# Down products of two row tiles in one bank, in the feed-forward part of a two-layer kernel

### What is the reference?

```python
def _matmul_lora(x, w, a, b, scale=1.0):
    out = jnp.einsum('bsd,hd->bsh', x, w)
    out = out + jnp.einsum('bsr,hr->bsh', jnp.einsum('bsd,rd->bsr', x, a), b) * scale
    return out
gate = _matmul_lora(x, gate_w, gate_a, gate_b)
up = _matmul_lora(x, up_w, up_a, up_b)
hidden = jax.nn.silu(gate) * up
out = _matmul_lora(hidden, down_w, down_a, down_b)
```

### Which lines change?

- The down products are grouped by `DOWN`: pass 0 is for tile 0, and passes 1 to 5 are for two weight tiles each. In a pass, the products of both tiles for a row tile t of tokens are accumulated in the same bank, six matmuls, and VectorE adds the bank once.
- `BEFORE` says which `gate_up` items run before each pass: 1; 2 and 3; 4 and 5; 6 and 7; 8, 9 and 10; none.
- The split down weights get buffers of their own with four slots (`wdh`, `wdl`), and `hidh`, `hidl` have four slots instead of two. A slot is free when the pass of its old tile is over. Gate and up keep two slots.
- The folds of gate and up of tile j + 2 come after `gate_up(j)` for j >= 2 (those of tile 2 after `gate_up(1)`, those of tile 3 after pass 0).
- The third fold of tile j and the steps that follow it on the other engines (the third `add`, `high` and `low`) come between the halves of a `gate_up` item (`FOLD_IN_GATE_UP`) or in the middle of a down pass (`FOLD_IN_DOWN`); on ScalarE and GpSimd those of a down pass come where the pass stands in their order.
- The wait of the product for t becomes `ST * i + t - 1`, so that it is always the add two row tiles earlier, also for t = 0 and 1. The start values of `down_filled` and `added` go.

```diff
+DOWN = ((0,), (1, 2), (3, 4), (5, 6), (7, 8), (9, 10))
+BEFORE = ((1,), (2, 3), (4, 5), (6, 7), (8, 9, 10), ())
+HSLOTS = 4
+FOLD_IN_GATE_UP, FOLD_IN_DOWN = {2: 3, 3: 4, 5: 6, 7: 8, 9: 10}, {0: 2, 1: 5, 2: 7, 3: 9}
...
-        wh, wl = sb("wh2", [P, 6, BLK], F32R), sb("wl2", [P, 6, BLK], F32R)
+        wh, wl = sb("wh2", [P, 4, BLK], F32R), sb("wl2", [P, 4, BLK], F32R)
+        wdh, wdl = sb("wdh", [P, HSLOTS, BLK], F32R), sb("wdl", [P, HSLOTS, BLK], F32R)
...
-        hidh, hidl = sb("hidh", [P, 2, S], F32R), sb("hidl", [P, 2, S], F32R)
+        hidh, hidl = sb("hidh", [P, HSLOTS, S], F32R), sb("hidl", [P, HSLOTS, S], F32R)
...
+        def folded_after(j):
+
+            return 2 if j == 1 else j + 2
+
+        def slot_free(eng, j):
+
+            if j >= HSLOTS:
+                eng.wait_ge(down_filled, ST * next(i + 1 for i, group in enumerate(DOWN) if j - HSLOTS in group))
+
+        def part_free(eng, j, which):
+
+            if which == 2:
+                slot_free(eng, j)
+            elif j >= 2:
+                eng.wait_ge(gu_filled, 2 * j - 2)
...
                 for b in range(NB):
                     if between:
                         between[b]()
+                    if b and j in FOLD_IN_GATE_UP:
+                        fold(FOLD_IN_GATE_UP[j], 2)
...
+            def down(i, members):
+                if i == 0:
                     pe.wait_ge(a_low, len(A_TILES))
-                pe.wait_ge(hid_low, 2 * j + 2)
-                pe.wait_ge(w_split, 3 * j + 3)
+                pe.wait_ge(hid_low, 2 * members[-1] + 2)
+                pe.wait_ge(w_split, 3 * members[-1] + 3)
                 for t in range(ST):
-                    if not (j == 0 and t < 2):
-                        pe.wait_ge(added, ST * j + max(1, t))
-                    products(pe, ps[:, 4 + t % 2, :], (hidh[0:n, par, t * P:(t + 1) * P], hidl[0:n, par, t * P:(t + 1) * P]),
-                             (wh[0:n, 3 * par + 2, :], wl[0:n, 3 * par + 2, :]), True, True).then_inc(down_filled, 1)
+                    if t == ST // 2 and i in FOLD_IN_DOWN:
+                        fold(FOLD_IN_DOWN[i], 2)
+                    if not (i == 0 and t < 2):
+                        pe.wait_ge(added, ST * i + t - 1)
+                    for j in members:
+                        n, slot = rows(j), j % HSLOTS
+                        last = products(pe, ps[:, 4 + t % 2, :], (hidh[0:n, slot, t * P:(t + 1) * P], hidl[0:n, slot, t * P:(t + 1) * P]),
+                                        (wdh[0:n, slot, :], wdl[0:n, slot, :]), j == members[0], j == members[-1])
+                    last.then_inc(down_filled, 1)
...
-            for j in range(FT):
-                if j + 1 < FT:
-                    gate_up(j + 1)
-                if j + 2 < FT:
-                    fold(j + 2, 0)
-                    fold(j + 2, 1)
-                down(j)
-                if j + 2 < FT:
-                    fold(j + 2, 2)
+            for i, members in enumerate(DOWN):
+                for j in BEFORE[i]:
+                    gate_up(j)
+                    fold_tile(folded_after(j))
+                down(i, members)
+                if i == 0:
+                    fold_tile(3)
...
+            for i in range(len(DOWN)):
+                for j in BEFORE[i]:
+                    hidden(j)
+                    add_tile(folded_after(j))
+                if i:
+                    dve.wait_ge(added, ST * i)
                 for t in range(ST):
-                    dve.wait_ge(down_filled, ST * j + (t + 2))
+                    if t == ST // 2 and i in FOLD_IN_DOWN:
+                        add(FOLD_IN_DOWN[i], 2)
+                    dve.wait_ge(down_filled, ST * i + t + 1)
                     nc.vector.tensor_tensor(resid[:, t, :], ps[:, 4 + t % 2, :], resid[:, t, :], ALU.add).then_inc(added, 1)
-                if j + 2 < FT:
-                    add(j + 2, 2)
+                if i == 0:
+                    add_tile(3)
```

More of the change, by code:

```diff
@@ L1625, in spread, with raw_tile, part_tile @@
                     araw[:, c0:c1, :].unsqueeze(2).to_broadcast([P, c1 - c0, RROWS // RANK, RANK]))
-        def tile(buf, j, which):
+        def raw_tile(j, which):
             k = 3 * (j % 2) + which
-            return buf[:, k, 0:DT * rows(j)] if which < 2 else buf[0:rows(j), k, :]
+            return raw[:, k, 0:DT * rows(j)] if which < 2 else raw[0:rows(j), k, :]
+        def part_tile(parts, j, which):
+            gate_up_part, down_part = parts
+            if which < 2:
+                return gate_up_part[:, 2 * (j % 2) + which, 0:DT * rows(j)]
+            return down_part[0:rows(j), j % HSLOTS, :]
+        HIGH, LOW = (wh, wdh), (wl, wdl)
+        def folded_after(j):
[8 more added lines that the diff above has]
+                eng.wait_ge(gu_filled, 2 * j - 2)
         def fold_bank(j, which):
@@ L1658, in _ @@
         def _(pe):
-            pe.sem_inc(down_filled, 1)
             def turn_a(i):
@@ L1762, in high @@
                 act.wait_ge(fold_added, f + 1)
[L1763 to L1768, removed]
+                part_free(act, j, which)
+                nc.scalar.activation(part_tile(HIGH, j, which), raw_tile(j, which), ACT.Copy).then_inc(w_high, 1)
             def silu(j):
@@ L1772, in silu @@
                 for b in range(NB):
+                    if b and j in FOLD_IN_GATE_UP:
+                        high(FOLD_IN_GATE_UP[j], 2)
                     act.wait_ge(gu_filled, 2 * j + (b + 1))
@@ L1795, in _, with high_tile @@
             high(1, 2)
[L1796 to L1799, removed]
-                if j + 2 < FT:
-                    for which in range(3):
-                        high(j + 2, which)
+            def high_tile(j):
+                if j < FT:
+                    for which in range(2):
+                        high(j, which)
+            for i in range(len(DOWN)):
+                for j in BEFORE[i]:
+                    silu(j)
+                    hidden(j)
+                    high_tile(folded_after(j))
+                if i in FOLD_IN_DOWN:
+                    high(FOLD_IN_DOWN[i], 2)
+                if i == 0:
+                    high_tile(3)
         @block.vector
         def _(dve):
-            dve.sem_inc(added, 1)
             nc.vector.memset(lraw[:], 0.0).then_inc(l_zero, 1)
@@ L1826, in add @@
                     dve.wait_ge(raw_in[3 * (j % 2) + which], 16 * (j // 2))
-                nc.vector.tensor_tensor(tile(raw, j, which), fold_bank(j, which), tile(raw, j, which), ALU.add).then_inc(fold_added, 1)
+                nc.vector.tensor_tensor(raw_tile(j, which), fold_bank(j, which), raw_tile(j, which), ALU.add).then_inc(fold_added, 1)
             def hidden(j):
@@ L1831, in hidden @@
                 for b in range(NB):
+                    if b and j in FOLD_IN_GATE_UP:
+                        add(FOLD_IN_GATE_UP[j], 2)
                     dve.wait_ge(silu_done, 2 * j + (b + 1))
@@ L1851, in _, with add_tile @@
             nc.vector.tensor_tensor(stc[band, GU_COLS], lraw[band, GU_COLS], stc[band, GU_COLS].bitcast(F32), ALU.subtract).then_inc(gu_low, 1)
[L1852 to L1858, removed]
+            def add_tile(j):
+                if j < FT:
+                    for which in range(2):
+                        add(j, which)
+            for i in range(len(DOWN)):
+                for j in BEFORE[i]:
+                    hidden(j)
+                    add_tile(folded_after(j))
+                if i:
+                    dve.wait_ge(added, ST * i)
                 for t in range(ST):
-                    dve.wait_ge(down_filled, ST * j + (t + 2))
+                    if t == ST // 2 and i in FOLD_IN_DOWN:
+                        add(FOLD_IN_DOWN[i], 2)
+                    dve.wait_ge(down_filled, ST * i + t + 1)
                     nc.vector.tensor_tensor(resid[:, t, :], ps[:, 4 + t % 2, :], resid[:, t, :], ALU.add).then_inc(added, 1)
-                if j + 2 < FT:
-                    add(j + 2, 2)
+                if i == 0:
+                    add_tile(3)
         @block.gpsimd
@@ L1872, in low @@
                 pool.wait_ge(w_high, f + 1)
[L1873 to L1878, removed]
+                part_free(pool, j, which)
+                nc.gpsimd.tensor_tensor(part_tile(LOW, j, which), raw_tile(j, which), part_tile(HIGH, j, which).bitcast(F32), ALU.subtract).then_inc(w_split, 1)
             def hidden(j):
-                n, par = rows(j), j % 2
+                n, slot = rows(j), j % HSLOTS
                 for b in range(NB):
+                    if b and j in FOLD_IN_GATE_UP:
+                        low(FOLD_IN_GATE_UP[j], 2)
                     pool.wait_ge(hid_high, 2 * j + (b + 1))
                     cols = slice(b * BLK, (b + 1) * BLK)
-                    nc.gpsimd.tensor_tensor(hidl[0:n, par, cols], hid[0:n, b, :], hidh[0:n, par, cols].bitcast(F32), ALU.subtract).then_inc(hid_low, 1)
```

(13 more changed lines are left out.)

18 lines of the change are left out of this document (9 added, 9 removed).

### What does the profiler show before the change?

One profiled execution on the slowest core, in us unless ns is written; L12 is line 12 of the kernel. 1 busy time (PEld: TensorE's weight loads), 2 busy tenths in 40 slices (PEclk: granted clock), 3 DMA queues, 4 the chain that ended last, 5 costly groups with the idle time before them and its releaser, 6 DMA issues. The chain is left out here.

```text
span 1853.1 us, 33064 instructions
## 1 busy us (share of the span) xinstructions
PE 1694.5 (91%) x10983; PEld 1265.3 (68%) x10983; DVE 1141.9 (62%) x2007; ACT 717.8 (39%) x1514; POOL 812.7 (44%) x806
## 2 busy tenths in 40 slices
PE   5558989999788999999999999999999999889998
PEld 4323434335677878878878878878878878767776
DVE  6467767721486676676576676576676576543444
ACT  4225545565115515415415425425325325431211
POOL 4039999500065255255255265255255353133331
PEclk9679999999999999999999999999999999989999
DMA  6920000000111001001001001001001001011111
GB/s 125 117 41 2 2 1 1 2 2 12 34 39 29 13 18 35 8 18 35 7 18 35 7 18 36 6 18 41 1 18 41 1 18 52 3 55 41 34 31 46
DMA packets 38716, 49.09 MB, mean 26 GB/s; under 512 B 12373, under 2 KB 20789, under 8 KB 38565
## 3 DMA queue, kind: packets, MB, share of 16 engines
q1 hardware_dynamic: 38586, 47.21, 11.5%
HBM read 37.56 MB, written 2.10 MB: 21 GB/s over the span
## 5 line engine op out<-in xcount | busy, mean ns | idle before, releaser
L1463 DVE TENSOR_TENSOR ptnl<-ps,ptnh 128x512 fp32r<-128x512 f32 (+1 forms) x320 | 204.0, 638 | 135.6 <-ACT ptnh L1381 130.0
L1381 ACT ACTIVATE ptnh<-ps 128x512 fp32r<-128x512 f32 (+1 forms) x320 | 177.6, 555 | 268.4 <-PE ps L1307 265.4
L666 ACT ACTIVATE pt<-ps 128x512 f32<-128x512 f32 x288 | 171.8, 597 | 178.3 <-PE ps L479 90.2
L817 DVE TENSOR_REDUCE negm<-ps 128x128 f32 (+13 forms) x256 | 186.6, 754 | 83.3 <-PE ps L455 70.1
L71 PE MATMUL ps<-xth,wh 128*128 128x512 f32 (+1 forms) x560 | 225.3, 402 | 5.7 <-POOL wl L1878 4.1
L73 PE MATMUL ps<-xth,wl 128*128 128x512 f32 (+1 forms) x560 | 222.9, 398 | 0.0
L72 PE MATMUL ps<-xtl,wh 128*128 128x512 f32 (+1 forms) x560 | 222.8, 398 | 0.0
L1451 DVE TENSOR_REDUCE negm<-ps 128x1 f32<-128x768 f32 (+3 forms) x224 | 183.5, 819 | 33.3 <-PE ps L1285 30.7
L71 PE MATMUL ps<-ptnh,vh 128*128 128x256 f32 x576 | 183.8, 319 | 9.9 <-DVE ptnl L1463 9.4
L980 POOL TENSOR_SCALAR onehot<-idx,lutl 128x512 f32<-128x512 bf16 x64 | 128.2, 2003 | 98.0 <-DVEq L805 91.6
L73 PE MATMUL ps<-ptnh,vl 128*128 128x256 f32 x576 | 161.3, 280 | 0.0
(11 more groups left out here) (218 smaller groups left out, 3849.3 us busy)
## 6 DMA issues: line engine op xcount, KB each, us to landing
raw<-in_w SPq DMA_DIRECT2D x48, 256.0 KB, 2.6
raw<-in_wo SPq DMA_DIRECT2D x32, 256.0 KB, 2.7
qstack<-qpart SPq DMA_DIRECT2D x56, 128.0 KB, 15.5
raw<-in_gate_main SPq DMA_DIRECT2D x10, 256.0 KB, 2.7
raw<-in_up_main SPq DMA_DIRECT2D x10, 256.0 KB, 2.8
raw<-in_down_main SPq DMA_DIRECT2D x10, 256.0 KB, 2.6
resid<-in_x SPq DMA_DIRECT2D x4, 512.0 KB, 5.1
out<-resid SPq DMA_DIRECT2D x8, 256.0 KB, 2.0
```

The lines of the kernel that those rows point to most:

```text
L666: nc.scalar.activation(pt[:, at, :], ps[:, TB[at], :], ACT.Exp).then_inc(exp_done, 1)
L817: nc.vector.tensor_reduce(negm[:, t % 2, bass.ds(h, 1)], ps[:, m_bank(t, j):m_bank(t, j) + 4 // m_slots(t), :].rearrange("p b c -> p (b c) ...
L1381: nc.scalar.activation(ptnh[:, i % PT_RING, 0:w], ps[:, b, 0:w], ACT.Copy).then_inc(high_ready, 1)
L1463: nc.vector.tensor_tensor(ptnl[:, i % PT_RING, 0:w], ps[:, b, 0:w], ptnh[:, i % PT_RING, 0:w].bitcast(F32), ALU.subtract).then_inc(low_rea ...
```

### What were the times without the change?

| | us |
|---|---|
| median of 3 runs | 1855.44 |
| lowest, highest | 1854.67, 1855.77 |
| profiled execution, its own time | 1854.87 |
| its span, first to last instruction | 1853.1 |
| TensorE busy | 1694.5 (91%) |
| VectorE busy | 1141.9 (62%) |
| GpSimd busy | 812.7 (44%) |
| ScalarE busy | 717.8 (39%) |

### Faster or slower?

The edit saved 1.2% of the run time.

| | before | changed |
|---|---|---|
| median of the comparison, us | 1855.61 (4 runs) | 1834.2 (4 runs: 1831.87 to 1836.73) |
| ratio, 95% interval | | 0.9884 (0.9866 to 0.9901) |
| profiled execution, its own time and span | 1854.87, 1853.1 | 1836.73, 1834.9 |
| first down product to the end of the span | 194.95 | 175.22 |

The profile of the same kernel has the feed-forward stage as it was forecast, so the question is what the other 1.7 us are.

What follows compares the result with a forecast made beforehand. Bound: latency of the loop of three matmuls and an add over two banks. Profiled 1854.87 us less 19.5 (sum 19.48) gives 1835.4; the median, 0.57 above, gives 1835.9 us. Range, to hold 8 in 10: 1834.3 to 1839.5.

Steps and rivals of the forecast that it cites:

- The bound and its mechanism: Down products: latency of the loop product, add, product bounds them; 1.75 us per two tiles against 1.39 us of TensorE work.
- The sum of the stage: Standstill removed from the down parts of tiles 1 to 10: 15.64 + 1.60 + 1.04 + 1.20 = 19.48 us.
- lower bound: Passes 1 to 5: at 0.228 us per matmul, 240 matmuls give another 1 us, hence 1834.9 us.
- Pass 0: Down pass of tile 0 alone keeps three matmuls per bank; fold's 0.24 us saved, next add 0.28 later; net 0.
- rival A: Head of each pass still waits before the third row tile: 1.10 us in five passes, 1841.4 us; 10% in part or whole.
- the 0.06 us by the weight load: Head of a pass: time to spare before the third row tile's weight load would wait for the first add.
- Rival B: Down passes: a gap belongs to every wait for an add, not the latency; 7.4 us kept, 1843.3 us; 4%.
- Rival C: Second of two gate-and-up items in a row waits for GpSimd's split; a 16.8 us chain would give 1859.1 us; 2%.
- D: TensorE's semaphore increments cost 26 ns each; 40 fewer give 1.05 us more gain, 1834.9 us; 4%.
- 0.57 us above the profiled execution: Whole kernel: offset of the runs' median from the profiled time, taking the forecast from 1835.4 to 1835.9 us.
- half a microsecond of scatter: Whole kernel: allowance below 1834.9 us that set the range's lower end at 1834.3 us.

Runs made afterwards that it cites:

- first version with all tiles paired: Changed kernel with passes of 2, 2, 2, 2 and 3 tiles, five slots, tile 2 folded inside tile 1's item; 1839.06 us, ratio 0.9909.
- the second and third comparison: The changed kernel run again without edit, against the kernel before: 1836.69 us, ratio 0.9901, and 1836.74 us, ratio 0.9900.

### Why the prediction missed by a hair

**The bound and its mechanism: right.** The loop of three matmuls and an add over two banks was the bound. Pairing ended it. Loading the loop again brought the same pattern back at a price that the loop's sum gives, and the number of adds and the waits as such were ruled out.

**The sum of the stage: right, with small errors on both sides.** 19.48 us forecast, 19.73 in the first pair of profiles. In detail, the down products gained 0.9 us that the sum did not count, since in a pass without gaps they follow at 0.2285 us and not at the 0.2323 of gate and up. The prediction kept that for its lower bound. On the other side tile 8's down part had held 0.28 us less standstill than the seven others (7.25 us), and the items of gate and up take 0.44 us more. The first matmul after the folds takes 0.05 us longer, and in five places this now falls to an item (0.26 us); the three items right behind a down pass take 11.19 us instead of 11.15 (0.13 us), and why is open. Pass 0 gave 0.10 where 0 was put.

**The head of a pass, rival A: did not occur.** In all three passes that needed the cover there is no gap. The run with one more operation there shows that the cover was about 0.26 us, that of the matmul; the 0.06 us by the weight load, on which the case for A rested, was too small.

**Rival B** fell with the timeline: a wait still stands before the products of every bank and shows no gap. **Rival C** did not occur in the change itself: no item of gate and up waits for a split. It did occur, in the first version with all tiles paired, at the one place where GpSimd's order put the split behind something later. **D**, a price for increments, isn't needed: the 0.9 us of the faster pace are spread over every matmul of a pass, those with an increment and those without (0.227 to 0.229 us at each of the six places of a bank), and in the kernel before a matmul behind an increment started no later than one behind none (0.232 us both). No run took increments away alone.

**What failed is the step from the stage to the whole time, and with it the range at its lower end.** The prediction took the median of the runs as 0.57 us above the profiled execution, and allowed "half a microsecond of scatter" below 1834.9, which gave 1834.3. Neither held. The profiled execution measured 1836.73 us instead of 1835.4: the stage gave 19.73, and the parts ahead of it took 1.53 more. The median was not 0.57 above it but 2.53 below. Both terms came from three runs within 1.1 us, and the scatter is several times larger: 13 times of the changed kernel lie between 1831.87 and 1841.72, and twelve of the unchanged one between 1853.63 and 1860.01. I estimate from these that a median of four is uncertain by one to two microseconds. The first one, 1834.2, was low; the second and third comparison gave 1836.7, and the median over all is 1836.37, 0.5 above the forecast. With 2 us at either end the range would have held all three. That the forecast itself lies so near the median of all 13 is in part luck, since the errors inside the sum cancel (0.9 and 0.10 against 0.28 and 0.44). A part of the scatter is the clock, which falls at a standstill in some executions and not in others; what decides that, and what makes the first 300 us differ, is open.

### What carries over to other kernels?

Where TensorE fills two PSUM banks in turn and another engine empties them, compare one bank's whole loop (products, tail, add, release) with the time TensorE has for both banks; here 3 matmuls lost to it by 0.36 us a period and 6 matmuls had 0.4 us to spare. Read the starts, not the view of waits, which showed half of the 19.5 us: it counts a wait only from the drawn end of the matmul before it. When two long items come to stand in a row, look through each engine's order for a step that becomes possible only at the end of an item and stands ahead of one that the next item needs. And take the width of a range from how far whole runs scatter, over more than three of them, not from how well one stage repeats.

### What did the runs show of the hardware that was not expected?

- Matmuls with 512 columns follow at 0.2273 to 0.2286 us in the paired down passes and at 0.2320 to 0.2332 us in gate and up, at the same granted clock of 1.00, in all three profiles of the changed kernel. The down products of the kernel before, whose passes have gaps, follow at 0.232 us where they run in a row. Why is open.
- A whole program's time scatters by 6 to 10 us on one core, while the last stage repeats to 0.04 us. In the profiles with the start untouched the first down product comes anywhere from 1653.28 to 1661.68 us.
- The same standstill of TensorE in the same code is followed by a stretch at the lower level in some executions and not in others: 2.1 us ahead of tile 1's item, in nine of eleven profiles; 1.04 and 0.82 us at 970 us, in two of eleven, and each such stretch there costs 1.6 us. In the last stage a standstill of 3.03 us (4.0 us with the folds in front of it) was followed by one, and gaps of 1.1 us in every period left the clock at 1.00 in both profiles of the kernel before.
